# Queries and keys as two float32r parts of 48 and 50 rows, in two halves of the partitions

## The chip, the cores and the metric

One core of a Trainium2 chip (trn2) runs the whole kernel as one launch. The metric is device time in microseconds (us) of one execution; lower is better.

## The reference, cut to what matters

The inputs are `x` and `ctx`, both 8 x 512 x 256 float32. The kernel computes one cross-attention layer with 16 heads of 16 channels, a residual, a layer norm, and an expert layer that picks one of 8 experts by row:

```python
q = layernorm(x) @ Wq.T + bq;  k = ctx @ Wk.T + bk;  v = ctx @ Wv.T + bv      # 16 heads of 16
attn = softmax(q @ k^T)                       # no scale: the scores are large, so q, k need float32 accuracy
x1 = x + layernorm2(attn @ v + layernorm(x)) * gamma + beta
f = layernorm(x1);  e = argmax(f @ gate.T)
out = x1 + f + expert_w[e] @ f
```

The softmax is not scaled, so an error in a score goes straight into an exponent. That is why both versions cut q and k into parts whose products add up to nearly the float32 product.

## The kernel before, in words

The engines are programmed by hand, each with its own instruction list and with semaphores between them. B = 8 batches, S = 512 rows, 4 tiles of 128 rows in a batch, and 16 heads in 4 groups of 4, so there are 32 groups G (`GALL`).

**Phase 1** (lines 1111 to 1183 for TensorE) runs once for each batch n: TensorE makes K (12 float32r matmuls), transposes the normed x, makes V (24 matmuls of 256 columns) and Q (12 matmuls). ScalarE casts the result with its bias to the first bfloat16 part (`high_parts`, L611), VectorE takes the rest (`take_rest`, L793), ScalarE casts that rest to the second part (`middle_part`, L622), and GpSimd subtracts again for the third part (`low_part`, L483). `store_parts` (L332 to L337) writes 3 blocks of q and 4 of k to DRAM, 256 KB each, 7 DMAs for each batch. VectorE's in-order work for a batch is: statistics of the next x (L765, L769), `take_rest` for q of the batch before and k of this one, `xnT_lo` (L846), the norm of the next x (`norm_batch`, four L782), and V with its bias (L855).

**Phase 2** (L1221 to L1246) runs once for each group G. `load_op` (L355 to L362) has brought q and k of four heads back as 96 rows: six blocks of 16 channels, so that one matmul adds the six partial products. For each of the four heads h TensorE works through this list, in this order: a shifted score `st` (L1199; its output is transposed scores minus the row maximum, 99 rows with three more for the parts of the maximum), a score for the maximum `mx` (L1106, for group G + 2), `st`, `mx`, `st`, then `attend` for group G - 1 (L1211, 4 heads side by side in four column strips of the array, real float32), then `mx`, `st`, `mx`. So the cycle seen from `attend` is: attend, mx, st, mx, st (next head), mx, st, mx, st, attend. VectorE reduces every pair of `mx` outputs to maxima (L799, a unit; 8 units for each group; two units have PSUM room). ScalarE turns every `st` output into probabilities (L710, exp; three PSUM banks). The maxima of a group are transposed (L805), cut into three bfloat16 parts by ScalarE and GpSimd (L628, L629, L464, L467, L469), stored to DRAM (`store_shift`, L368) and fetched as three rows of `q_op` (`fetch_shift`, L374). The SP queue issues all of these DMAs in order: `load_op` for G + 3, then `store_shift` and `fetch_shift` for G + 1. Groups 30 and 31 have no `mx`. 

**Phase 3** (L1294 to L1308) is the expert layer, 32 tiles, with 24 float32r matmuls of 512 columns for each tile (L1261). The change does not touch it.

The matmuls of phases 1 and 3 are float32r with 128 rows; those of the scores in phase 2 are bfloat16 with 96 and 99 rows.

Of the kernel before, what the change touches and what calls it, by code (L numbers as in the profile page):

```python
# [25 lines left out]
P = 128  # L26
F32 = mybir.dt.float32
# [6 lines left out]
H = 16  # L34
# [3 lines left out]
Q_STORED, Q_PAIRS = (1, 0, 2), (0, 0, 1)  # L38
K_STORED, K_PAIRS = (2, 0, 1, 0), (1, 2, 0)
Q_BLOCKS, K_BLOCKS = [[stored[start + i] for start in pairs for i in range(2)]  # L40
                      for stored, pairs in ((Q_STORED, Q_PAIRS), (K_STORED, K_PAIRS))]
assert sorted(zip(Q_BLOCKS, K_BLOCKS)) == [(0, 0), (0, 1), (0, 2), (1, 0), (1, 1), (2, 0)]
NBLK = len(Q_BLOCKS)


def xattn_ffn_kernel(nc: bass.Bass, x, ctxT, WqT, bq, WkT, bk, WvT, bv, gamma, beta, gateT, expertT, identity_in, out):
# [9 lines left out]
    ROWS = NBLK * DH  # L56
    SROWS = ROWS + 3
# [3 lines left out]
    with ExitStack() as ctx:  # L61
# [35 lines left out]
        q_op = sb("q_op", [P, H, S], BF16)  # L97
        k_op = sb("k_op", [P, H, S], BF16)
# [6 lines left out]
        shift = sb("shift", [P, 2, 32])  # L105
        recip = sb("recip", [P, 2, DH])
        shift_parts = sb("shift_parts", [P, 2, 3, 32], BF16)
        shift_rest = sb("shift_rest", [P, 2, 32])
# [16 lines left out]
        def over_work(name, shape):  # L125
# [13 lines left out]
            for i, name in enumerate(("wk_lo", "wv_lo", "wq_lo"))]  # L139
# [7 lines left out]
        parts = [take(2 * 3 * KC * S // 2).bitcast(BF16).rearrange("p (q a m s) -> p q a m s", q=2, a=3, m=KC)  # L147
                 for _ in range(2)]
        rest = take(2 * KC * S).rearrange("p (q m s) -> p q m s", q=2, m=KC)
# [4 lines left out]
        q_free, k_free = [t[:, 0:2 * HG, :].rearrange("p h s -> p (h s)").bitcast(F32) for t in (q_op, k_op)]  # L154
# [17 lines left out]
        op_scr = nc.dram_tensor("op_scr", [B, 2, KC, len(K_STORED) * DH, HH * S], BF16, kind="Internal").ap()  # L172
        sh_scr = nc.dram_tensor("sh_scr", [2, 3, P, 32], BF16, kind="Internal").ap()
# [37 lines left out]
        rest_done = [sem("rest_q"), sem("rest_k")]  # L211
        last_copied = [sem("last_copied_q"), sem("last_copied_k")]
        mid_done = [sem("mid_q"), sem("mid_k")]
# [4 lines left out]
        STORES = (len(Q_STORED) * LOADS, len(K_STORED) * LOADS)  # L218

        op_loaded = [sem(f"op_loaded{g}") for g in range(NG)]  # L220
        OP_LOADS = (len(Q_PAIRS) + len(K_PAIRS)) * LOADS
# [3 lines left out]
        shift_set = sem("shift_set")  # L225
        sh_hi = sem("sh_hi")
        sh_rest = sem("sh_rest")
        sh_mid = sem("sh_mid")
# [69 lines left out]

        def for_batches(eng, body):

            body(0)
            with eng.Fori(1, B - 1) as b:
                body(b)
            body(B - 1)

        @block.sync
        def _(sp):
# [24 lines left out]
            def store_parts(n, j, side):  # L332
                sp.wait_ge(lo_done[side], n + 1)
# [46 lines left out]
            with sp.Fori(1, B // 2 - 1) as p:  # L380
                phase1(p)
# [962 lines left out]
```

## Time and profile before

| | |
|---|---|
| time, median of 2 runs | 693.71 us (692.42 to 695.01) |
| span of the profiled execution | 691.7 us |
| TensorE (PE) busy | 655.9 us, 95% |
| VectorE (DVE) busy | 612.6 us, 89% |
| ScalarE (ACT) busy | 424.2 us, 61% |
| GpSimd (POOL) busy | 318.5 us, 46% |
| phase 1, with its end | about 0 to 110 us |
| phase 2 | about 110 to 484 us |
| phase 3 | about 484 to 691 us |

The span is from the first to the last instruction. Nothing around it is recorded for the profiled execution apart; its span lies 2.0 us under the median of the two runs and 0.7 us under the faster of them. A matmul's record is longer than the time that it keeps the array (they are pipelined), so what a matmul costs is read from the distance between the starts of neighbours, not from its length. PEld is the loading of the weights, which may run beside a matmul.

### The profile page before, as it was taken

What the parts mean: (1) busy time and instruction counts of PE and PEld (TensorE: products, weight loads), DVE (VectorE), ACT (ScalarE), POOL (GpSimd) and SP (SyncE); (2) the same over time, 40 slices, a digit from 0 to 9 for tenths busy, and PEclk for the clock granted to TensorE, in tenths of its full rate; (3) what the DMA queues carried; (4) which work ended last, traced back from release to release, by engine and by line L of the source; (5) the groups of instructions that cost most, each with busy time, mean ns of one, the idle gap of its engine ahead of it and who ended that gap; (6) DMA issues with size and microseconds to landing.
All of it is one profiled execution on the core that took longest, in us unless ns stands there. A gap on an engine that the chain in (4) does not pass through costs nothing.

```text
span 691.7 us, 13773 instructions
## 1 busy us (share of the span) xinstructions
PE 655.9 (95%) x3456; PEld 339.6 (49%) x3456; DVE 612.6 (89%) x1167; ACT 424.2 (61%) x860; POOL 318.5 (46%) x459
## 2 busy tenths in 40 slices
PE   5989879999999999999999999987999999999997
PEld 4877742323222222222222222221688888888886
DVE  5999979898989898989898899886899999989987
ACT  5867656777777777777777777788232323233231
POOL 6665644121212121221212121226698888888882
PEclk9999987999999999999999999999999999999999
DMA  8679865323132313132222223501011111111100
GB/s 249 222 249 293 258 184 143 94 51 94 51 95 50 93 50 93 50 85 57 80 63 74 69 64 79 170 3 26 19 44 45 45 45 43 33 45 45 45 31 24
DMA packets 62793, 61.48 MB, mean 89 GB/s; under 512 B 26416, under 2 KB 54320, under 8 KB 62512
## 3 DMA queue, kind: packets, MB, share of 16 engines
q1 hardware_dynamic: 62768, 61.19, 30.3%
q8 instruction: 11, 0.18, 0.1%
q14 instruction: 14, 0.11, 0.1%
HBM read 41.49 MB, written 19.66 MB: 88 GB/s over the span
## 4 chain that ended last, share of the span: by engine, by line
PE 81%; DVE 9%; issue 4%; ACT 2%; DMA 2%; POOL 1%; SPq 1%; DVEq 0%; POOLq 0%; ACTq 0%
PE ps L1261 25%; PE ps L1211 18%; PE ps L1106 17%; PE ps L1199 15%; DVE row_max L799 3%; PE ps L1073 2%; PE ps L1269 2%; PE ps L1254 1%; DMA work<-in_x 1%; ACT work L710 1%; DVE xnT_lo L846 1%; DVE work L793 1%; DVE zT L782 1%; PE ps L1133 1%; DVE bn L765 1%
## 5 line engine op out<-in xcount | busy, mean ns | idle before, releaser
L799 DVE TENSOR_REDUCE row_max<-ps 128x2 f32<-128x1024 f32 x256 | 301.8, 1210 | 39.5 <-PE ps L1106 39.4
L710 ACT ACTIVATE work<-ps 128x512 f32<-128x512 f32 x512 | 271.3, 603 | 84.1 <-PE ps L1199 83.1
L1106 PE MATMUL ps<-k_op,q_op 96*128 96x512 bf16 x512 | 197.1, 392 | 6.8 <-DVE row_max L799 3.5
L1199 PE MATMUL ps<-q_op,k_op 99*128 99x512 bf16 x512 | 193.9, 383 | 7.0 <-ACT work L710 6.3
L1211 PE MATMUL ps<-work,v_aug 128*32 128x512 f32 x1024 | 136.0, 604 | 3.4 <-issue 2.2
L1106 PEld LDWEIGHTS ps<-k_op,q_op 96*128 96x128 bf16 x512 | 49.2, 98 | 165.0 <-DVE row_max L799 114.0
L1261 PE MATMUL ps<-experts_hi,xfT_hi 128*128 128x512 f32 x256 | 105.2, 411 | 0.0
L1261 PE MATMUL ps<-experts_lo,xfT_hi 128*128 128x512 f32 x256 | 100.7, 393 | 0.0
L1261 PE MATMUL ps<-experts_hi,xfT_lo 128*128 128x512 f32 x256 | 100.7, 393 | 0.0
L1199 PEld LDWEIGHTS ps<-q_op,k_op 99*128 99x128 bf16 x512 | 49.7, 98 | 62.8 <-ACT work L710 21.3
L521 POOL TENSOR_TENSOR z_sb<-zt,recip 128x256 f32<-128x256 f32 x32 | 23.8, 745 | 112.1 <-DVE recip L881 112.1
L464 POOL TENSOR_TENSOR shift_rest<-shift,shift_parts 128x32 f32<-128x32 f32 x32 | 7.8, 245 | 145.7 <-ACT shift L629 145.7
L1005 DVE SCALAR_TENSOR_TENSOR k_op<-ps,k_op 128x256 f32<-128x256 f32 x162 | 68.9, 473 | 1.5 <-PE ps L1261 1.4
L738 ACT ACTIVATE work<-ps,k_op 128x256 f32<-128x256 f32 x62 | 26.1, 472 | 60.6 <-PE ps L1261 60.6
L1261 PEld LDWEIGHTS ps<-experts_lo,xfT_hi 128*128 128x128 f32 x256 | 48.0, 188 | 10.5
L1261 PEld LDWEIGHTS ps<-experts_hi,xfT_hi 128*128 128x128 f32 x256 | 48.2, 188 | 8.5
L1261 PEld LDWEIGHTS ps<-experts_hi,xfT_lo 128*128 128x128 f32 x256 | 48.3, 189 | 8.3
L570 POOL TENSOR_TENSOR k_op<-k_op,work 128x256 f32<-128x256 f32 x62 | 45.9, 740 | 6.6 <-POOL k_op L570 2.1
L1211 PEld LDWEIGHTS ps<-work,v_aug 128*32 128x32 f32 x1024 | 20.6, 108 | 57.2 <-ACT work L710 38.8
L728 ACT ACTIVATE work<-ps 128x256 f32<-128x256 f32 x32 | 12.3, 384 | 58.7 <-PE ps L1254 58.7
L483 POOL TENSOR_TENSOR work<-work 128x1024 bf16<-128x1024 f32 x16 | 34.6, 2163 | 28.2 <-ACT work L622 28.2
L878 DVE STREAM_TRANSPOSE zt<-zT 128x256 f32<-128x256 f32 x64 | 38.3, 603 | 0.1
(104 smaller groups left out, 850.9 us busy)
## 6 DMA issues: line engine op xcount, KB each, us to landing
op_scr<-work SPq DMA_DIRECT2D x56, 256.0 KB, 2.6
q_op<-op_scr SPq DMA_DIRECT2D x96, 128.0 KB, 2.6
k_op<-op_scr SPq DMA_DIRECT2D x96, 128.0 KB, 2.7
work<-in_ctxT SPq DMA_DIRECT2D x8, 512.0 KB, 4.7
work<-in_x SPq DMA_DIRECT2D x8, 512.0 KB, 5.5
q_op<-in_x SPq DMA_DIRECT2D x32, 128.0 KB, 2.1
out<-k_op SPq DMA_DIRECT2D x32, 128.0 KB, 1.7
v_all<-in_expertT SPq DMA_DIRECT2D x1, 2048.0 KB, 8.5
```

What stands on the lines that cost most here:

```text
L483: nc.gpsimd.tensor_tensor(parts[j][:, side, 2, :, :], rest[:, side, :, :], parts[j][:, side, 1, :, :], ALU.subtract).then_inc(lo_done[side ...
L521: nc.gpsimd.tensor_tensor(z_sb[:, i, :, :], zt[:, i, :, 0:DH], recip[:, i, :].rearrange("p (c a) -> p c a", a=1).broadcast_to([P, DH, DH]) ...
L570: nc.gpsimd.tensor_tensor((even, result)[e][j], even[j], scaled[j][:, e, :], ALU.add).then_inc(sum_done, 1)
L710: nc.scalar.activation(probs[:, g % 2, h, kt, :], st_bank(TT * (HG * g + h) + kt), ACT.Exp).then_inc(exp_done, 1)
L738: nc.scalar.activation(scaled[j][:, e, :], ps[:, E // 2 - 1, e * D:(e + 1) * D], ACT.Copy, scale=chosen[j][:, MIX + e:MIX + e + 1]).then_i ...
L799: nc.vector.reduce_max(row_max[:, i, 2 * unit:2 * unit + 2], mx_bank(G, unit), AX_X).then_inc(max_done, 1)
L878: nc.vector.transpose(zt[:, i, half, :], zT[:, i, :].rearrange("p (a c) -> p c a", c=DH)[:, half]).then_inc(zt_done, 1)
L1005: nc.vector.scalar_tensor_tensor(total, out_e, chosen[j][:, e:e + 1], total, ALU.mult, ALU.add).then_inc(mix_done, 1)
L1106: ins = nc.tensor.matmul(mx_bank(G, unit)[:, qt % 2, :], q_op[0:ROWS, hd, qt * P:(qt + 1) * P], k_op[0:ROWS, hd, :], start=True, stop=True)
L1199: nc.tensor.matmul(st_bank(n), k_op[0:SROWS, hd, kt * P:(kt + 1) * P], q_op[0:SROWS, hd, :], start=True, stop=True).then_inc(st_ready, 1)
L1211: ins = nc.tensor.matmul(ps[2 * DH * h:2 * DH * (h + 1), ZT_BANK, :], v_aug[:, i, kt, h, :], probs[:, i, h, kt, :], start=(kt == 0), stop= ...
L1261: ins = nc.tensor.matmul(dst, l[:, j, c, :], r[:, c, cols], start=(n == 0), stop=(n == len(passes) - 1))
```

## The change

Q and k are now cut into two float32r parts instead of three bfloat16 parts. Three products (high x high, high x low, low x high) of 16 channels give 48 rows, and two more rows carry the two parts of the maximum (50 rows; the rows of k against them hold -1 now, and ScalarE copies the maximum without changing its sign). Heads of even number lie in partitions 0 to 63, heads of odd number in partitions 64 to 127. The order of TensorE's list is as before, so the `st` and `mx` between two heads' changes work on the same half, and the half changes once for each head.

What goes: `middle_part` (ScalarE) and `low_part` (GpSimd) in phase 1; ScalarE's second copy (L629) and two of GpSimd's three small operations (L464, L467) for each group. What changes in size: 4 stores of 512 KB for each batch in place of 7 of 256 KB; `load_op` has 8 DMAs (rows of 2 KB) in place of 6 (rows of 4 KB), with the same 768 KB; `fetch_shift` has 4 DMAs in place of 3. VectorE's `take_low` has the instruction of `take_rest`, without the waits for the parts of the batch before, and writes the low part itself. For the last batch, GpSimd's `last_low` does what `last_rest` and `low_part` did. SP's loop over phase 1 is written out. Before its first two groups ScalarE waits for the last low parts.

```diff
-Q_STORED, Q_PAIRS = (1, 0, 2), (0, 0, 1)
-K_STORED, K_PAIRS = (2, 0, 1, 0), (1, 2, 0)
+Q_LOADS = ((0, 16, 0), (16, 48, 0))
+K_LOADS = ((0, 32, 0), (32, 48, 0))
...
-    ROWS = NBLK * DH
-    SROWS = ROWS + 3
+    ROWS = 3 * DH
+    SROWS = ROWS + 2
+    HALF = P // 2
+    PAIRS = HG // 2
...
-        q_op = sb("q_op", [P, H, S], BF16)
+        q_op = sb("q_op", [P, H // 2, S], F32R)
...
+        def mx_head(unit):
+            return unit // 2
...
             def store_parts(n, j, side):
-                sp.wait_ge(lo_done[side], n + 1)
-                sp.wait_ge(mid_done[side], n + 1)
-                for i, part in reversed(list(enumerate((Q_STORED, K_STORED)[side]))):
+                sp.wait_ge(lo_done[side], KC * (n + 1))
+                for i in range(2):
...
             def load_op(b, g):
-                for side, dst, pairs in ((0, q_op, Q_PAIRS), (1, k_op, K_PAIRS)):
-                    for i, start in enumerate(pairs):
-                        sp.dma_start(dst[2 * DH * i:2 * DH * (i + 1), HG * g:HG * (g + 1), :],
-                                     op_scr[b, side, m, DH * start:DH * (start + 2), h0 * S:(h0 + HG) * S].rearrange(
-                                         "r (h s) -> r h s", s=S)).then_inc(op_loaded[g], LOADS)
+                for side, dst, loads in ((0, q_op, Q_LOADS), (1, k_op, K_LOADS)):
+                    for par in range(2):
+                        for first, end, start in loads:
+                            sp.dma_start(dst[HALF * par + first:HALF * par + end, PAIRS * g:PAIRS * (g + 1), :].bitcast(F32),
+                                         op_scr[b, side, m, start:start + end - first, :].rearrange(
+                                             "r (h s) -> r h s", s=S)[:, h0 + par:h0 + HG:2, :]).then_inc(op_loaded[g], LOADS)
...
             def low_shift(G, i):
                 pool.wait_ge(sh_hi, G + 1)
-                pool.wait_ge(shift_set, G + 1)
-                nc.gpsimd.tensor_tensor(shift_rest[:, i, :], shift[:, i, :], shift_parts[:, i, 0, :],
-                                        ALU.subtract).then_inc(sh_rest, 1)
...
+                nc.gpsimd.tensor_tensor(shift_parts[:, i, 1, :], maxT[:, i, :], shift_parts[:, i, 0, :].bitcast(F32),
                                         ALU.subtract).then_inc(sh_lo, 1)
...
-            def low_part(n, j, side):
-                pool.wait_ge(mid_done[side], n + 1)
-                pool.wait_ge(rest_done[side], KC * (n + 1))
-                nc.gpsimd.tensor_tensor(parts[j][:, side, 2, :, :], rest[:, side, :, :], parts[j][:, side, 1, :, :],
-                                        ALU.subtract).then_inc(lo_done[side], 1)
...
-            def middle_part(n, j, side):
-                act.wait_ge(rest_done[side], KC * (n + 1))
-                nc.scalar.activation(parts[j][:, side, 1, :, :], rest[:, side, :, :], ACT.Copy).then_inc(mid_done[side], 1)
...
-                hd = HG * g + h
-                ins = nc.tensor.matmul(mx_bank(G, unit)[:, qt % 2, :], q_op[0:ROWS, hd, qt * P:(qt + 1) * P], k_op[0:ROWS, hd, :],
+                head = mx_head(unit)
+                rows = slice(HALF * (head % 2), HALF * (head % 2) + ROWS)
+                pair = PAIRS * g + head // 2
+                ins = nc.tensor.matmul(mx_bank(G, unit)[:, qt % 2, :], q_op[rows, pair, qt * P:(qt + 1) * P], k_op[rows, pair, :],
                                        start=True, stop=True)
...
-                nc.tensor.matmul(st_bank(n), k_op[0:SROWS, hd, kt * P:(kt + 1) * P], q_op[0:SROWS, hd, :],
+                rows = slice(HALF * (h % 2), HALF * (h % 2) + SROWS)
+                pair = PAIRS * g + h // 2
+                nc.tensor.matmul(st_bank(n), k_op[rows, pair, kt * P:(kt + 1) * P], q_op[rows, pair, :],
                                  start=True, stop=True).then_inc(st_ready, 1)
```

## Rows read from the trace of the kernel before

**Rows 1.** The page: busy us, share of the span and instructions of two engines.
```profile
PE 655.9 (95%) x3456; PEld 339.6 (49%) x3456; DVE 612.6 (89%) x1167; ACT 424.2 (61%) x860; POOL 318.5 (46%) x459
```

**Rows 2.** Stretches: length, busy us by engine, granted clock, DMA share, GB/s.
```profile
51.00:69.00 18.00, 16.59 (x103) 14.40 (x101) 17.88 (x38) 13.63 (x19) 10.66 (x6) 1.00 0.89 286
...
300.00:400.00 100.00, 98.71 (x550) 29.22 (x552) 90.91 (x105) 77.11 (x165) 21.67 (x53) 1.00 0.25 66
...
560.00:600.00 40.00, 40.00 (x195) 32.95 (x194) 36.31 (x121) 12.44 (x32) 34.02 (x46) 1.00 0.14 43
```

**Rows 3.** Groups of instructions: shapes, count, busy us, mean ns, idle before, releasers.
```profile
L799 DVE TENSOR_REDUCE row_max<-ps 128x2 f32<-128x1024 f32 x256 | 301.8, 1210 | 39.5 <-PE ps L1106 39.4
...
L1106 PE MATMUL ps<-k_op,q_op 96*128 96x512 bf16 x512 | 197.1, 392 | 6.8 <-DVE row_max L799 3.5 <-ACT work L617 1.3 <-DVE work L793 1.2
L1199 PE MATMUL ps<-q_op,k_op 99*128 99x512 bf16 x512 | 193.9, 383 | 7.0 <-ACT work L710 6.3 <-DMA q_op<-sh_scr 0.4
L1211 PE MATMUL ps<-work,v_aug 128*32 128x512 f32 x1024 | 136.0, 604 | 3.4 <-issue 2.2
...
L1106 PEld LDWEIGHTS ps<-k_op,q_op 96*128 96x128 bf16 x512 | 49.2, 98 | 165.0 <-DVE row_max L799 114.0 <-issue 12.6 <-ACT work L617 1.8
...
L1261 PEld LDWEIGHTS ps<-experts_hi,xfT_hi 128*128 128x128 f32 x256 | 48.2, 188 | 8.5
```

**Rows 4.** Timeline of phase 2: start us, length us, engine, line, operation.
```profile
300.23 1.07 PE L1211 MATMUL ps<-work,v_aug 128*32 128x512 f32 x8
...
301.23 0.39 PE L1106 MATMUL ps<-k_op,q_op 96*128 96x512 bf16 x1
...
301.46 0.38 PE L1199 MATMUL ps<-q_op,k_op 99*128 99x512 bf16 x1
301.46 0.10 PEld L1106 LDWEIGHTS ps<-k_op,q_op 96*128 96x128 bf16 x1
...
302.77 0.38 PE L1199 MATMUL ps<-q_op,k_op 99*128 99x512 bf16 x1
...
303.08 1.07 PE L1211 MATMUL ps<-work,v_aug 128*32 128x512 f32 x8
303.11 1.83 SPq L374 DMA_DIRECT2D q_op<-sh_scr  x3
...
304.08 0.39 PE L1106 MATMUL ps<-k_op,q_op 96*128 96x512 bf16 x1
...
311.82 1.06 PE L1211 MATMUL ps<-work,v_aug 128*32 128x512 f32 x8
```

**Rows 5.** Timeline of phase 3, TensorE alone: float32r matmuls behind two transposes.
```profile
561.45 0.48 PE L1261 MATMUL ps<-experts_hi,xfT_hi 128*128 128x512 f32 x1
561.76 0.39 PE L1261 MATMUL ps<-experts_hi,xfT_lo 128*128 128x512 f32 x1
561.99 0.39 PE L1261 MATMUL ps<-experts_lo,xfT_hi 128*128 128x512 f32 x1
```

**Rows 6.** Timeline of phase 1, VectorE (two batches' norms) and GpSimd.
```profile
49.20 3.75 DVE L782 TENSOR_SCALAR work<-work,mv,rstd 128x256 f32<-128x256 f32 x4
...
59.75 3.78 DVE L782 TENSOR_SCALAR zT<-work,mv,rstd 128x256 f32<-128x256 f32 x4
...
50.33 2.15 POOL L483 TENSOR_TENSOR work<-work 128x1024 bf16<-128x1024 f32 x1 [0.40 <-ACT work L622]
```

**Rows 7.** The line of the norm: count, shortest/median/longest in ns.
```profile
L782 DVE TENSOR_SCALAR work<-work,mv,rstd x16: 400/406/2297, 10.3 to 73.7; 128x256 f32<-128x256 f32 x16
```

**Rows 8.** Timeline of phase 1, TensorE: the end of V, the start of Q.
```profile
57.76 0.28 PE L1073 MATMUL ps<-wv_lo,experts_hi 128*128 128x256 f32 x1
59.07 0.47 PE L1073 MATMUL ps<-xnT_hi,wq_hi 128*128 128x512 f32 x1 [1.03 <-issue]
```

**Rows 9.** DMA issues: count, KB each, median us from issue to landing.
```profile
op_scr<-work SPq DMA_DIRECT2D x56, 256.0 KB, 2.6
...
work<-in_x SPq DMA_DIRECT2D x8, 512.0 KB, 5.5
```

More of the change, by code:

```diff
@@ L146, in xattn_ffn_kernel @@
         off[0] = 8192
[L147 to L149 removed]
+        parts = [over_work(f"parts{j}", [4 * KC, S]).rearrange("p (q a m) s -> p q a m s", q=2, a=2)
+                 for j in range(2)]
+        whole = [ctx_in[0], x_in[0].rearrange("p t d -> p (t d)").rearrange("p (m s) -> p m s", m=KC)]
         probs = work[:, :].rearrange("p (g h k q) -> p g h k q", g=2, h=HG, k=TT)
[L154 removed]
+        q_free, k_free = [nc.alloc_sbuf_tensor_at(name, [P, 8 * D], F32, offset=at)[:, :]
+                          for name, at in (("q_free", q_offset), ("k_free", k_offset))]
         x_res = [q_free[:, i * D:(i + 1) * D] for i in (0, 1)]
@@ L379, in _ @@
             phase1(0)
-            with sp.Fori(1, B // 2 - 1) as p:
+            for p in range(1, B // 2 - 1):
                 phase1(p)
             for side in range(2):
-                sp.wait_ge(op_stored[side][0], STORES[side])
+                sp.wait_ge(op_stored[side][0], STORES)
+            sp.wait_ge(ones_set, 2 * NG)
             load_op(0, 0)
@@ L496, in phase1 @@
                         low_ctx(n + 1, 1 - j, p + j)
-                    if not (known(n) and n == 0):
-                        low_part(n - 1, 1 - j, 0)
                     if known(n) and n == B - 1:
-                        last_rest(1)
-                    low_part(n, j, 1)
+                        last_low(1)
             phase1(0)
@@ L507, in _ @@
             low_shift(0, 0)
[L508 to L509 removed]
+            last_low(0)
             pool.wait_ge(bias_v_in, LOADS)
@@ L662, in phase1 @@
                         take_std(n + 1, 1 - j)
-                    if not (known(n) and n == 0):
-                        middle_part(n - 1, 1 - j, 0)
-                    middle_part(n, j, 1)
                     act.wait_ge(xn_done, n + 1)
@@ L678, in _ @@
             high_shift(0, 0)
-            middle_part(B - 1, 1, 0)
             def e_take_std(r, n=2):
@@ L702, in phase2 @@
                             act.wait_ge(st_ready, n + 1)
-                            if h == 0 and kt == 0 and known(G) and G == 1:
+                            if h == 0 and kt == 0 and known(G) and G < 2:
                                 for side in range(2):
-                                    for j in range(2):
-                                        act.wait_ge(op_stored[side][j], STORES[side] * (B // 2))
+                                    act.wait_ge(lo_done[side], KC * B)
+                                    for j in range(2 * G):
+                                        act.wait_ge(op_stored[side][j], STORES * (B // 2))
                             if h == 0 and kt == 0 and not (known(G) and G < 2):
```

106 lines of the change are left out of this document (46 added, 60 removed).

## The prediction

> **What bounds the kernel now.** I read the page's busy shares first [rows 1]: TensorE 95%, VectorE 89%. Both are averages, so next come the stretches [rows 2]. Phase 1 (51 to 69 us) has VectorE at 17.88 of 18 us, with the DMA engines at 0.89. Phase 2 (300 to 400 us) has TensorE at 98.7 and VectorE at 90.9 of 100 us, clock 1.00. Phase 3 is not touched. So two questions decide: what VectorE does in phase 1, and what a head costs TensorE in phase 2.
>
> Phase 2 is read from starts [rows 4]. From attend to the first `mx` 1.00 us (300.23 to 301.23); that `mx` to its `st` 0.23; six more distances of 0.218 up to the last `st` (301.46 to 302.77, 1.31); last `st` to the next attend 0.31. Together 2.85 us for a head, 11.40 for a group. The group takes 11.59 (300.23 to 311.82), so 0.19 are stalls, and waits of the matmuls themselves are 6.8 and 7.0 us in the whole run [rows 3]. TensorE is the bound. VectorE is close behind: 90.91 us in 100 is 10.54 for a group, only 1.05 less. Whatever TensorE loses goes straight into the time; of what it gains VectorE lets through a part.
>
> Phase 1 repeats every 10.55 us: the norm's four instructions start at 49.20 and again at 59.75 [rows 6]. They take 3.75 us, though the median of one is 0.406 and the longest 2.297 us [rows 7], so one of four is held, until GpSimd's `low_part` is through (50.33 + 2.15 = 52.48, and 49.20 + 3.75 = 52.95). TensorE is not the bound here: 1.03 us before Q it waits [rows 8].
>
> **Phase 1, step by step.** `low_part` goes (two of 2.15 us for each batch), and with it what holds the norm. Four norms unheld take some 4 x 0.36 = 1.45, so VectorE's chain falls by 2.3, to about 8.3 us. That isn't what the batch falls to, since two others are late next. TensorE: 10.55 less the 1.1 without matmul before Q (57.88 to 59.07) is 9.45. DMA: 0.89 of 10.55 is 9.4 us; bytes go from 7 x 256 + 2 x 512 = 2816 KB to 4 x 512 + 1024 = 3072 KB (1.09), so 10.25 if bytes set it; the rows of a store are twice as long and half as many, so 9.4 or less if their number does. A batch then takes 9.45 to 10.25; I take 9.75, as TensorE's order and a DMA queue that is nearly full seldom fit without a gap. Seven norms follow a `low_part`: 7 x 0.8 = **-5.6 us** (ends: -7.7 and -2). ScalarE's `middle_part` and the waits of `take_rest` cost nothing now (they lie beside VectorE's chain) and give nothing. A load of x lands in 5.5 us [rows 9] and is issued a batch ahead, so it stays covered, with four stores ahead of it instead of seven.
>
> **Phase 2, the matmul.** Float32r against bfloat16: neighbouring float32r matmuls start 0.23 apart (561.76 to 561.99) [rows 5], bfloat16 0.218 [rows 4]. Their weights take 188 ns against 98 [rows 3]; beside a running matmul that is hidden (301.46: load and matmul start together), but behind a change of the array's division it is not. Behind the two transposes the first distance is 0.31 (561.45 to 561.76), that is 0.08 more; behind attend in bfloat16 it is 0.23, 0.01 more. A head then costs 1.00 + 0.31 + 6 x 0.23 + 0.32 = 3.01 us if nothing overlaps. That 48 rows cost what 128 do I take from the bfloat16 rows, which have 96 and 99 and run at the stream of 512 columns.
>
> **Phase 2, the halves.** Once for each head the half changes, between the `mx` behind `st` 3 and the next head's `st` 0. Those two use different rows of the array and different PSUM banks. That strips of the array work at one time is seen in attend: eight records, 604 ns each [rows 3], and all of them in 1.07 us [rows 4]. These are column strips; row strips appear nowhere in the trace. A gain of nothing (0) and of a whole distance (0.23) are the ends. I take 0.23, nearest to what attend does, where the eight come as one block: 2.78 us a head, 11.12 a group. The row strips have a page of the Trainium skill behind them: "TensorE: Matmul & The Clock Gate", section "The mechanism" (Part 3), lets matmuls of different row groups start some 4 ns apart; by it the saving is the whole distance, no run here shows it yet.
>
> VectorE then has 10.54 busy against 11.12, and its two units of PSUM must smooth one head with 2 x 0.6 us of extra work. Stalls are 0.19 now; I take 0.3. So 11.42, 0.17 less, in the 29 groups with both `mx` and attend: **-5 us** (ends: -13.6 with no stalls at all; none overlapping, below). Groups 30 and 31 have no `mx`: the dearer load behind attend costs 8 x 0.08 = **+0.6**.
>
> **Queues.** On SP the three more DMAs for each group (two in `load_op`, one in `fetch_shift`) are 3 x 0.61 us (1.83 for three at 303.11) [rows 4] in a queue that has under 6 of 11.59 us of issues. Only `fetch_shift` is near a deadline: 0.61 more on it, but two GpSimd operations and one of ScalarE less ahead of it, at some 0.3 us each. `st` waits for that fetch for 0.4 us in the run now [rows 3]. So nothing in the steady state. For group 0, `load_op` stands ahead of the fetch: up to 1.8 us later, with VectorE busy on group 1 meanwhile; if that cover is gone, all of it. I take +0.3, and -0.3 for the last group's chain. The eight fills of ones are off the path.
>
> **Sum.** 691.7 - 5.6 - 5 + 0.6 = 681.7 for the profiled execution. It lies 2.0 under the median of the runs, so **684 us** on that scale. The own range of this case: 679 to 688.
>
> **Rivals.**
> *The halves never overlap* (the change doesn't bring two halves to work at one time). 3.01 x 4 = 12.04, VectorE's stalls nearly gone, 12.1 with the rest: +0.5 x 29 = +15. 691.7 - 5.6 + 15 + 0.6 = 701.7, on the median's scale 704; with phase 1 giving only 2 and a group at 12.2, 710. This is the case on the other side; it decides as soon as the saving at the half's change is under (3.01 - 2.85) = 0.16 us, less the 0.05 that phase 1 pays for each of 116 heads, so about 0.11. For it: no row strip in this trace. Against: attend. 0.22.
> *Half of it*: the load for `st` 0 starts only with the `mx` before it and the matmul follows some 0.1 behind. 2.89 us a head, 11.7 a group with stalls, +3: 692. For it: in all rows a load starts with the matmul ahead of it, not earlier [rows 4]. 0.16.
> *Loads that don't hide in the same half.* Six more loads exposed at 0.08: 6 x 0.08 x 116 = +56, with the forecast's other terms about 740. Against it: at 301.46 a load on the same rows runs beside a matmul [rows 4], and TensorE is full in phase 3 with 188 ns loads [rows 2, 3]. 0.05. The same section of the Trainium skill's page says that LDWEIGHTS overlaps matmuls in flight only when the row group differs; the trace disagrees with this as a general rule (301.46).
> *More than the change overlaps*: the load behind attend is hidden too, 2.70 us a head, 10.8 a group; VectorE at 10.54 takes over with stalls, 11.1: -0.5 x 29 = -14, so 674. For it: the other half is free then. Against: behind attend nothing is ever loaded early (1.00 us each time, though the `mx` had its room). 0.10.
> *The clock falls* in phase 2, because half of the rows carry no work: 1.00 now [rows 2]; each per cent of the 370 us at half clock costs several us, over 720. No row speaks for it. 0.05.
>
> **How the numbers follow.** Forecast 0.42, half 0.16, no overlap 0.22, more 0.10, loads 0.05, clock 0.05. The range holds the forecast, half and nearly all of no overlap: 676 to 708. Left out: loads, clock, most of "more", the tail of no overlap, together 0.2. Two per cent is what a measurement tells from no change: below 679.8 or above 707.6. Faster by over 2%: "more" and the low end of the forecast (0.06), 0.16. Slower by over 2%: loads, clock and about a third of no overlap, 0.18. Within: 0.66.
>
> **What would show it.** In the changed profile: no norm over 0.5 us in phase 1 and a period of 9.5 to 10.2; neighbouring `st` and `mx` 0.23 apart within a half; 0.31 behind attend; at the change of half two matmuls with (nearly) the same start, where no overlap shows 0.23; a group of 11.4 us, attend to attend. TensorE's busy share tells nothing of it. I am wrong if the period of phase 1 stays over 10.4 with the norms unheld (then DMA or ScalarE took over), if 64-row strips cost more to change from and to attend than 1.00 and 0.32, or if VectorE's waits grow while TensorE idles.

## The result

The changed kernel takes 739.44 us (median of 737.07 and 741.81) against 693.71 us: a ratio of 1.0646, interval 1.0587 to 1.0705, so 6.5% slower. The prediction, 684 us with a range of 676 to 708, was wrong, and on the wrong side. The profiled execution has a span of 735.3 us against 691.7, so 43.6 us have to be found.

The first view is the page of the changed kernel: the clock granted to TensorE in 40 slices of 18.4 us, and the groups of phase 2 (columns as in [rows 3]).

```profile
PEclk9999955699976999999999999975599999999999
L776 DVE TENSOR_REDUCE row_max<-ps 128x2 f32<-128x1024 f32 x256 | 302.6, 1210 | 75.6 <-PE ps L1085 74.7
L688 ACT ACTIVATE work<-ps 128x512 f32<-128x512 f32 x512 | 274.6, 601 | 134.2 <-PE ps L1179 134.0
L1179 PE MATMUL ps<-q_op,k_op 50*128 50x512 f32 x512 | 214.8, 488 | 15.5 <-ACT work L688 12.3
L1179 PEld LDWEIGHTS ps<-q_op,k_op 50*128 50x128 f32 x512 | 93.0, 208 | 73.7 <-ACT work L688 55.9
```

The same page of the kernel before has, for ScalarE's exp and for the weight load of `st`:

```profile
L710 ACT ACTIVATE work<-ps 128x512 f32<-128x512 f32 x512 | 271.3, 603 | 84.1 <-PE ps L1199 83.1
L1199 PEld LDWEIGHTS ps<-q_op,k_op 99*128 99x128 bf16 x512 | 49.7, 98 | 62.8 <-ACT work L710 21.3
```

Two things stand out. In three places the clock row has fives and sixes; before, the clock was low only from about 100 to 114 us. And the matmuls of `st` now wait longer for ScalarE's exp: 12.3 us at the matmul and 55.9 at its weight load, against 6.3 [rows 3] and 21.3 before.

The stretches say what each phase does (start:end, length, then busy time of PE, PEld, DVE, ACT, POOL, the granted clock, the DMA engines' share, GB/s). First three stretches, one in phase 1 and one in each of the two low places at the ends of phase 2; then two groups of phase 2, each from one store of the shift to the next (an interval, below):

```profile
51.00:69.00 18.00, 18.00 (x111) 15.84 (x111) 15.99 (x41) 10.69 (x16) 4.79 (x2) 1.00 0.96 342
121.00:138.00 17.00, 17.00 (x64) 6.41 (x56) 8.07 (x9) 7.55 (x16) 0.65 (x2) 0.50 0.14 34
486.00:530.00 44.00, 41.80 (x139) 11.88 (x140) 19.18 (x26) 22.43 (x43) 18.09 (x20) 0.50 0.05 13
...
217.08:235.04 17.96, 17.77 (x72) 6.38 (x64) 10.89 (x14) 8.88 (x20) 2.00 (x4) 0.55 0.18 47
320.29:332.29 12.00, 11.34 (x72) 4.80 (x64) 10.53 (x13) 8.94 (x20) 2.00 (x4) 1.00 0.24 64
```

The same view of the kernel before, for its first interval in phase 2 and for a usual one:

```profile
103.50:113.67 10.17, 9.16 (x20) 1.95 (x21) 9.89 (x10) 4.26 (x7) 7.63 (x8) 0.50 0.69 202
301.42:313.01 11.59, 11.51 (x65) 3.42 (x64) 10.54 (x13) 8.98 (x19) 2.49 (x6) 1.00 0.27 71
```

Phase 1 went in kind as forecast: TensorE is busy 18.00 of 18 us, VectorE has fallen from 17.88 [rows 2] to 15.99, and the DMA engines are at 0.96. The norm runs unheld, four instructions in 1.38 us, and comes every 9.28 us (10.55 before [rows 6]), as the timeline of the changed kernel shows (start, duration):

```profile
47.38 1.38 DVE L760 TENSOR_SCALAR work<-work,mv,rstd 128x256 f32<-128x256 f32 x4
56.66 1.38 DVE L760 TENSOR_SCALAR zT<-work,mv,rstd 128x256 f32<-128x256 f32 x4
```

Phase 2 is where the time went. Its stores of the shift mark 31 intervals in each trace. The whole difference divides at them so:

| stretch | before | after | difference |
|---|---|---|---|
| start to the first shift store | 103.5 | 97.2 | -6.3 |
| 24 intervals in which after has the full clock | 280.7 | 292.4 | +11.8 |
| 7 intervals in which it has not | 83.3 | 104.8 | +21.5 |
| last shift store to the end | 224.2 | 240.8 | +16.6 |

The last row is also the clock: from the last store, at 494.47, the clock is 0.50 until 530 us, 35.5 us long, and half of 35.5 is 17.8. At full clock an interval is 11.8 / 24 = 0.49 us longer than before (12.00 against 11.59 in the rows above, and 12.65 against 12.08 for every fourth). If the other 7 have that part too, it is 3.4 of their 21.5, and 18 are the clock's. So some 35 us come from a halved clock (18 and 16.6), some 15 from groups that are longer even at full clock, and phase 1 gives 6.3 back.

What TensorE does in a group at full clock is a timeline of the changed kernel, from one attend to the next:

```profile
301.15 1.07 PE L1191 MATMUL ps<-work,v_aug 128*32 128x512 f32 x8
302.15 0.50 PE L1085 MATMUL ps<-k_op,q_op 48*128 48x512 f32 x1
302.16 0.73 PE L1179 MATMUL ps<-q_op,k_op 50*128 50x512 f32 x2
302.50 0.62 PE L1085 MATMUL ps<-k_op,q_op 48*128 48x512 f32 x2
302.73 0.39 PE L1179 MATMUL ps<-q_op,k_op 50*128 50x512 f32 x1
302.92 0.60 ACT L688 ACTIVATE work<-ps 128x512 f32<-128x512 f32 x1 [1.04 <-PE ps L1179]
302.96 0.39 PE L1085 MATMUL ps<-k_op,q_op 48*128 48x512 f32 x1
303.16 2.35 DVE L776 TENSOR_REDUCE row_max<-ps 128x2 f32<-128x1024 f32 x2 [0.82 <-PE ps L1085]
303.57 0.18 PEld L1179 LDWEIGHTS ps<-q_op,k_op 50*128 50x128 f32 x1 [0.65 <-ACT work L688]
303.57 0.49 PE L1179 MATMUL ps<-q_op,k_op 50*128 50x512 f32 x1 [0.22 <-ACT work L688]
304.24 1.07 PE L1191 MATMUL ps<-work,v_aug 128*32 128x512 f32 x8 [0.18 <-ACT zT L671]
```

Seven matmuls start between 302.15 and 302.96, in 0.81 us; one after the other, with the measured distances of float32r (0.34 and five of 0.23, from e2 below), they would need 1.5. Behind attend the order of the program is `mx`, `st` 3, `mx`, all in one half of the rows, and only then `st` 0 in the other. The `st` at 302.16, 0.01 behind the `mx`, can only be that of the other half: it has overtaken two. (The exp of `st` 3 starts at 302.92, behind the end of the second of the two `st` in that line, 302.16 + 0.73 = 302.89, not behind the first.) The Trainium skill ("TensorE: Matmul & The Clock Gate", Part 3, "The mechanism") lets row strips start some 4 ns apart, and 302.15 and 302.16 come close to that; it also says that matmuls keep the order of the program in start and end, and this trace disagrees.

But then the eighth matmul waits. It is `st` 2, which needs a PSUM bank that the exp of `st` 3 gives back; that exp could not start before 302.92, as its `st` had stood behind attend. TensorE starts nothing between 302.96 and 303.57. VectorE in turn stood idle for 0.82 us, as the `mx` had come late as well, and then has 2.35 us of maxima to do. This head took 3.09 us, of which 0.18 is attend's own wait for ScalarE's copy of its last output, once in a group. The last head of the same group took 3.20; there the wait is VectorE's, the second of two `mx` starting at 311.99 instead of some 0.23 behind 311.50.

### The profile page after: what moved, and what is told of

The parts are those of the page before. It is cut to its first block, busy times and chain, and to the rows that moved or that the text cites. A ratio compares the mean times of both kernels' runs of the same rounds, so it can differ in the third digit from the quotient of the medians.

```text
span 735.3 us, 13580 instructions
## 1 busy us (share of the span) xinstructions
PE 697.6 (95%) x3456; PEld 404.9 (55%) x3456; DVE 599.1 (81%) x1167; ACT 407.2 (55%) x812; POOL 269.0 (37%) x383
## 4 chain that ended last, share of the span: by engine, by line
PE 67%; DVE 15%; issue 10%; ACT 4%; DMA 2%; SPq 2%; DVEq 0%; POOL 0%; POOLq 0%; ACTq 0%
PE ps L1241 23%; PE ps L1191 13%; PE ps L1085 10%; PE ps L1179 10%; DVE row_max L776 9%; PE ps L1050 5%; DVE zt L855 4%; ACT work L688 3%; PE ps L1112 2%; PE ps L1249 1%; DMA work<-in_x 1%; PE ps L1234 1%; PE ps L1117 1%; PE ps L1129 1%; SPq L374 1%
## 5 line engine op out<-in xcount | busy, mean ns | idle before, releaser
L1179 PE MATMUL ps<-q_op,k_op 50*128 50x512 f32 x512 | 214.8, 488 | 15.5 <-ACT work L688 12.3
L1085 PE MATMUL ps<-k_op,q_op 48*128 48x512 f32 x512 | 201.3, 474 | 5.9 <-DVE row_max L776 2.7
L1085 PEld LDWEIGHTS ps<-k_op,q_op 48*128 48x128 f32 x512 | 98.1, 206 | 148.0 <-DVE row_max L776 104.5
L1191 PE MATMUL ps<-work,v_aug 128*32 128x512 f32 x1024 | 155.6, 685 | 3.3 <-ACT zT L671 3.2
L1179 PEld LDWEIGHTS ps<-q_op,k_op 50*128 50x128 f32 x512 | 93.0, 208 | 73.7 <-ACT work L688 55.9
L507 POOL TENSOR_TENSOR z_sb<-zt,recip 128x256 f32<-128x256 f32 x32 | 25.9, 808 | 142.9 <-DVE recip L858 142.9
L465 POOL TENSOR_TENSOR shift_parts<-maxT,shift_parts 128x32 fp32r<-128x32 f32 x32 | 8.1, 252 | 172.2 <-ACT shift_parts L610 172.2
L982 DVE SCALAR_TENSOR_TENSOR k_free<-ps,k_free 128x256 f32<-128x256 f32 x162 | 69.0, 474 | 1.5 <-PE ps L1241 1.4
L716 ACT ACTIVATE work<-ps,k_free 128x256 f32<-128x256 f32 x62 | 26.0, 471 | 60.6 <-PE ps L1241 60.6
L1241 PEld LDWEIGHTS ps<-experts_lo,xfT_hi 128*128 128x128 f32 x256 | 48.0, 188 | 10.5
L556 POOL TENSOR_TENSOR k_free<-k_free,work 128x256 f32<-128x256 f32 x62 | 45.6, 736 | 6.6 <-POOL k_free L556 2.1
L706 ACT ACTIVATE work<-ps 128x256 f32<-128x256 f32 x32 | 12.3, 384 | 59.2 <-PE ps L1234 59.2
L461 POOL TENSOR_TENSOR experts_hi<-work,experts_hi 128x1024 fp32r<-128x1024 f32 x7 | 16.8, 2394 | 46.2 <-ACT experts_hi L616 46.2
```

The costliest lines, as they stand in the source:

```text
L507: nc.gpsimd.tensor_tensor(z_sb[:, i, :, :], zt[:, i, :, 0:DH], recip[:, i, :].rearrange("p (c a) -> p c a", a=1).broadcast_to([P, DH, DH]) ...
L556: nc.gpsimd.tensor_tensor((even, result)[e][j], even[j], scaled[j][:, e, :], ALU.add).then_inc(sum_done, 1)
L716: nc.scalar.activation(scaled[j][:, e, :], ps[:, E // 2 - 1, e * D:(e + 1) * D], ACT.Copy, scale=chosen[j][:, MIX + e:MIX + e + 1]).then_i ...
L982: nc.vector.scalar_tensor_tensor(total, out_e, chosen[j][:, e:e + 1], total, ALU.mult, ALU.add).then_inc(mix_done, 1)
L1085: ins = nc.tensor.matmul(mx_bank(G, unit)[:, qt % 2, :], q_op[rows, pair, qt * P:(qt + 1) * P], k_op[rows, pair, :], start=True, stop=True)
L1179: nc.tensor.matmul(st_bank(n), k_op[rows, pair, kt * P:(kt + 1) * P], q_op[rows, pair, :], start=True, stop=True).then_inc(st_ready, 1)
```

## The experiments

Three questions: what halved the clock, what sets a group at full clock, and what the parts are worth. A group's time is read at full clock unless said otherwise.

### What halves the clock

**e1: all heads in one half.** Every `mx` reads the first 48 rows, every `st` the first 50.

```diff
-                rows = slice(HALF * (head % 2), HALF * (head % 2) + ROWS)
+                rows = slice(0, ROWS)
...
-                rows = slice(HALF * (h % 2), HALF * (h % 2) + SROWS)
+                rows = slice(0, SROWS)
```

> All score and maximum matmuls use the lower half (partitions 0 to 49), so the odd heads' scores are computed from the even heads' rows; every instruction, its size and its order stay. Two theories of the half clock. Idle rows: a float32r matmul on 48 or 50 of 128 rows does not keep the clock up; then this kernel, with only one half ever at work, is no better than the changed one: mean clock under 0.92, 740 us or more. Waiting: the clock falls because the halves overlap and TensorE then waits for the exps; then this kernel (no overlap, neighbours 0.23 us apart, 3.0 us a head) keeps a clock of 0.98 or more and takes 700 to 706 us.

**e2: all rows at work.** The same serial order, but each matmul runs over 112 or 114 rows: the other half's rows are in it too, so that an output adds up the scores of two heads. The rows between the halves hold zeros in q (fills of q and k, not shown in the cut, see to that).

```diff
-                rows = slice(HALF * (head % 2), HALF * (head % 2) + ROWS)
+                rows = slice(0, HALF + ROWS)
...
-                rows = slice(HALF * (h % 2), HALF * (h % 2) + SROWS)
+                rows = slice(0, HALF + SROWS)
```

> The same float32r matmuls take all rows, 0 to 111 and 0 to 113: each adds up the scores of an even and an odd head (another computation, the same number, order and columns of matmuls), and nothing can overlap. Rows 48 to 63 of q are zeroed once in phase 1 for that. Idle rows: clock 0.98 or more, about 3.0 us a head, 700 to 706 us. Waiting: the same. If float32r by itself, and not its rows, keeps the clock low, it stays under 0.93 and 735 us or more.

e1 took 1015.27 us (ratio 1.4621, 1.4555 to 1.4687), e2 715.66 us (1.0306, 1.0262 to 1.0351). The stretch of a group in e1:

```profile
150.15:172.44 22.29, 22.29 (x66) 10.64 (x64) 11.07 (x12) 10.05 (x19) 1.99 (x4) 0.50 0.14 38
```

and in e2, with the first three matmuls behind an attend from its timeline:

```profile
323.63:335.92 12.29, 12.29 (x68) 6.39 (x64) 10.72 (x13) 8.86 (x20) 2.01 (x4) 1.00 0.24 68
...
324.31 0.50 PE L1089 MATMUL ps<-k_op,q_op 112*128 112x512 f32 x1
324.65 0.39 PE L1183 MATMUL ps<-q_op,k_op 114*128 114x512 f32 x1
324.89 0.39 PE L1089 MATMUL ps<-k_op,q_op 112*128 112x512 f32 x1
```

The two kernels have the same matmuls in number, order, type and columns. TensorE is busy in all of 22.29 us of e1, and in all of 12.29 us of e2; the clock is 0.50 in the one and 1.00 in the other. A busy TensorE with 48 and 50 rows at work did not get the full clock; with 112 and 114 it did. In e1 the clock was 0.50 from 94 to 807 us and rose only when the last `st` (803 us) was through. e2 also prices the serial float32r head: 0.34 behind attend, some 0.235 for each further distance, 12.29 a group.

The fall at the end of phase 1 is not the change's own: it is there with 96 and 99 rows (100.2 to 113.9 us before) and in e2 (97 to 114 us). What differs is how long it lasts: 13.7 us before, 17 in e2, 47.8 in the changed kernel (93.4 to 141.2). The end of phase 2 is another matter. There the kernel before kept the full clock though TensorE was little busy; the changed one, about as busy, lost it at 486 and had it back at 530, behind its last `st` (523.6). One stretch of the kernel before, then one of the changed kernel:

```profile
454.00:460.00 6.00, 4.42 (x26) 1.29 (x23) 4.39 (x7) 5.28 (x8) 1.35 (x2) 1.00 0.07 6
480.00:486.00 6.00, 4.40 (x27) 1.65 (x26) 4.87 (x7) 5.16 (x8) 1.15 (x3) 0.99 0.05 8
```

In all, the clock was low for 116 us of the changed kernel between 93 and 530 us, and for 17 us of e2 in the same phases.

**e9: few rows in bfloat16.** Is that float32r? Here the kernel before, in its own type, reads only part of its rows; the scores are then two of six blocks of products.

```diff
-... q_op[0:ROWS, hd, qt * P:(qt + 1) * P], k_op[0:ROWS, hd, :],
+... q_op[64:ROWS, hd, qt * P:(qt + 1) * P], k_op[64:ROWS, hd, :],
...
-... k_op[0:SROWS, hd, kt * P:(kt + 1) * P], q_op[0:SROWS, hd, :],
+... k_op[64:SROWS, hd, kt * P:(kt + 1) * P], q_op[64:SROWS, hd, :],
```

> The kernel before (bfloat16), with mx reading rows 64 to 96 and st rows 64 to 99 only: two of the six blocks of products and the shift's rows, so the scores are only part of the products. It has the same instructions, waits and DMAs as before; only the rows at work are 32 and 35 instead of 96 and 99. Theory 'few rows hold the clock down, whatever the type': granted clock 0.50 through phase 2, a group of 22 us or more, some 1010 us in all, as in e1. Rival 'only float32r with few rows does it': clock 1.00 in phase 2, groups of 11.6 us, 690 to 698 us.

It took 1085.95 us (1.5618, 1.5508 to 1.5729). A group of it, and two neighbouring matmuls:

```profile
162.41:187.03 24.62, 24.62 (x65) 3.98 (x64) 11.11 (x13) 10.26 (x19) 2.48 (x6) 0.50 0.14 34
...
313.08 0.60 PE L1199 MATMUL ps<-q_op,k_op 35*128 35x512 bf16 x1
313.61 0.60 PE L1106 MATMUL ps<-k_op,q_op 32*128 32x512 bf16 x1
```

The clock was 0.50 from 102 us, at the start of phase 2, to 880 us; the last `st` started at 873.6. So it isn't the type: few rows at work hold the clock down in bfloat16 as well. Against the kernel before, with its 11.56, nothing has changed but the rows that are read. The 1010 us that I expected were too few, since neighbouring bfloat16 matmuls start 0.53 apart here and not twice 0.218. At the same half clock those of 96 and 99 rows in the kernel before start 0.42 apart:

```profile
112.22 0.63 PE L1199 MATMUL ps<-q_op,k_op 99*128 99x512 bf16 x1
112.64 0.63 PE L1106 MATMUL ps<-k_op,q_op 96*128 96x512 bf16 x1
```

Why few rows cost 0.1 more than that is open.

### Which half the maximum's matmuls use

**e3: `mx` in the other half.** Neighbouring `mx` and `st` then lie in different halves.

```diff
-            return unit // 2
+            return unit // 2 ^ 1
```

> Neighbouring score and maximum matmuls lie in opposite halves (the maximum of head h runs as that of its neighbour). Head by exps: in the changed kernel a head takes 2.85 us because the last score before attend waits for the exp of the first score behind it, and that one starts 0.35 us behind attend, in the same half as a maximum. Here both start at once, so the head should shorten by 0.23 to some 2.62 to 2.7 us at full clock, a group to 10.8 to 11.2. If the halves' order doesn't matter, it stays at 12.0. Clock: idle rows says better than the changed kernel (both halves at work more often), waiting says no better.

Its median is 696.11 us beside 695.53 for the kernel before, single runs from 684.31 to 704.14; in that order their mean clocks were 0.960 (684.31) and 0.924 (704.14), so no interval is given. A group of the run at 695.12:

```profile
301.82:312.85 11.03, 10.61 (x72) 4.33 (x64) 10.47 (x13) 8.98 (x20) 2.01 (x4) 1.00 0.27 77
```

11.03 is below the kernel before (11.59) and close to VectorE's 10.47. With the two halves in turn nearly every matmul can run beside its neighbour, and there was no fall of the clock in the middle of phase 2. It fell all the same at 94 to 128, at 432 to 439 and at 446 to 487 us, which takes back what the shorter groups gain, and a late load of the shift, queued behind the 2 MB of the experts' weights, cost 3.56 us once:

```profile
434.43 0.79 PE L1179 MATMUL ps<-q_op,k_op 50*128 50x512 f32 x1 [3.56 <-DMA q_op<-sh_scr]
```

**e7: e3 with the experts' load issued earlier**, behind the fetch of group 28, so that the later ones aren't behind it.

```diff
-                if known(b) and b == B - 1:
-                    sp.wait_ge(v_aug_done, NG * (B - 1))
-                    sp.dma_start(experts, ...)
...
+                    if known(G) and G == GALL - NG:
+                        sp.wait_ge(v_aug_done, NG * (B - 1))
+                        sp.dma_start(experts, ...)
```

> Only the move of the expert weights' DMA, on the kernel with neighbours in opposite halves; no matmul added. There a fetch of a shift lands 3.6 us late behind the 2 MB of weights. If that gap counts by itself, it gives 3 to 5 us, 689 to 693; the half clock at both changes of phase stays (mean clock 0.94 to 0.95).

692.10 us (0.9956, 0.9918 to 0.9994), at the edge of no difference. The last three groups took 11.34, 11.19 and 12.55 instead of 11.3, 16.37 and 12.39 us. The clock still falls at both ends of phase 2; the mean is 0.95.

**e5 and e6: matmuls of 128 rows put in** where the clock falls, at the two ends of phase 2, in the changed kernel (e5) and in e3 (e6). They write to banks that are overwritten afterwards. Both also have e7's move.

```diff
+            def full_rows(bank, times=1):
+                for _ in range(times):
+                    nc.tensor.matmul(ps[:, bank, :], wv_hi[:, 0, 0:P], xfT_hi[...], start=True, stop=True)
...
+                            if known(G) and G == 0 and second:
+                                full_rows(6)
```

> The changed kernel with 128-row float32r matmuls added whose result nobody reads: one ahead of each of group 0's eight units of maxima, two behind each of group 1's, one for each unit in group 0's turn of phase 2, one for each head without maxima at the end (7); and the expert weights' DMA is issued behind the fetch of the first shift of the last batch instead of ahead of it. If rows at work set the clock, the half clock goes from both changes of phase (94 to 142 and 486 to 530 us) and mean clock rises from 0.92 to 0.97 or more; what stays against before is 12.0 us a group instead of 11.6, so 693 to 703 us. If the clock falls because of what the groups themselves do, it stays near 0.92 and 735 us.

> The same additions on the kernel with neighbours in opposite halves, whose groups take 11.03 us. Rows at work: clock 0.98 or more, half clock gone from 95 to 129 and 445 to 487 us, which gives back some 7 and 16 us: 665 to 675 us, faster than both kernels. Otherwise 690 or more.

They made it worse: e5 751.5 us (1.0832, 1.0777 to 1.0888), against 739.44 for the changed kernel; e6 705.37 us (1.0173, 1.01 to 1.0245), against 692.10 for e7. I had expected 693 to 703 and 665 to 675, with mean clocks of at least 0.97 and 0.98; in no run were they over 0.93 and 0.95. The second interval of e5:

```profile
114.26:141.27 27.01, 27.01 (x62) 13.71 (x65) 12.31 (x12) 12.08 (x23) 0.51 (x2) 0.50 0.13 32
```

With 14.31 in the changed kernel, this interval grew by 12.7 us. The added matmuls did not bring the clock back there (it was down from 95 to 153 us, in the changed kernel from 93 to 141), and they ran at the half clock. So these two runs do not bear out the simple reading that some full rows among the others are enough; how many, and where, would hold the clock is not known. One thing they show beside it: in e5 the clock stayed at 1.00 from 153 to 470 us, through the same groups in which the changed kernel lost it twice. So what the groups themselves do doesn't settle those two falls.

### What sets a group at full clock

**e4: `st` 3 ahead of `mx` behind attend**, so that its exp comes sooner.

```diff
-                            mx(h, 1, 0)
                             st(h, 3)
+                            mx(h, 1, 0)
```

> The changed kernel with one swap in each head: behind attend the score comes first, then the two maximum matmuls. Head by exps: the first exp comes 0.23 us earlier, so a head takes 2.62 to 2.7 us at full clock instead of 2.85, a group 10.8 to 11.3 instead of 12.0; VectorE (10.54 us for a group) is next. If TensorE itself set the 2.85, it stays. The time then depends on the clock: waiting expects a better one, idle rows the same 0.90 to 0.93.

**e10: exp over 256 of 512 columns**, attend reading those twice. **e11: maxima over 256 of 512 keys.** **e12: both.** TensorE's work is the same in all three.

```diff
-... activation(probs[:, g % 2, h, kt, :], st_bank(...), ACT.Exp)
+... activation(probs[:, g % 2, h, kt, 0:S // 2], st_bank(...)[:, 0:S // 2], ACT.Exp)
...
-... reduce_max(row_max[:, i, at:at + 2], mx_bank(G, unit), AX_X)
+... reduce_max(row_max[:, i, at:at + 2], mx_bank(G, unit)[:, :, 0:S // 2], AX_X)
```

> The changed kernel, with ScalarE's exp on 256 of the 512 columns, and attend reading those 256 columns twice: TensorE, VectorE and the DMAs keep all their work, the probabilities are those of one half of the queries. Theory 'the chain over ScalarE sets the head' (attend, mx, st 3, its exp, which frees the bank of the next head's st 2, attend): an exp falls from 0.57 to about 0.35, a head from 2.85 to about 2.65, and a group at full clock from 11.97 to between 11.1 and 11.4 (VectorE's 10.5 and its waits are then the bound). Rival 'TensorE's matmuls or VectorE's maxima set it': the group stays between 11.8 and 12.0. The time itself depends on how long the clock is halved: 712 to 740.

> The changed kernel, with VectorE's row maxima taken over 256 of the 512 keys (so the shift is the maximum of half a row); TensorE, ScalarE and the DMAs keep all their work. VectorE's 8 maxima of a group fall from 1.21 to some 0.67 us each, its busy time of a group from 10.5 to about 6.2. Theory 'two chains, over ScalarE and over VectorE, take turns in setting the head, so that easing one gives little': the group at full clock falls from 11.97 to between 11.4 and 11.8, as with the halved exp (11.62). Rival 'VectorE is the bound that is left': 10.9 or less. Rival 'VectorE has no part in it': 11.9 to 12.0.

> The changed kernel with both the exp and the row maxima on 256 of 512 columns, so that TensorE waits for neither: what its own work takes for a group. If a head's seven overlapping matmuls save what the trace shows (seven starts in 0.81 us), a head takes 1.00 for attend and 0.35 + 0.81 + 0.1 + 0.3, 2.4 to 2.6 us, and a group 9.8 to 10.6 at full clock. Rival 'the overlap is only the single one of the prediction': 2.78 us a head, 11.1 or more a group. Theory 'the chains set the changed kernel's 11.97': this run is clearly below both e10 (11.62) and e11.

e4 took 715.55 us (1.0305, 1.0262 to 1.0348), e10 716.08 (1.0299, 1.0121 to 1.0476), e11 717.73 and e12 689.95 (one run each, beside 693.68 for the kernel before). The times hold different amounts of half clock, so the groups are what is compared: one of e4, e10, e11 and e12 in this order, each from its own trace.

```profile
208.53:220.19 11.66, 11.32 (x71) 4.99 (x64) 10.45 (x14) 9.07 (x20) 2.01 (x4) 1.00 0.23 60
```
```profile
264.44:276.06 11.62, 11.26 (x68) 5.00 (x64) 10.40 (x13) 5.87 (x19) 2.00 (x4) 1.00 0.26 72
```
```profile
264.95:276.57 11.62, 10.60 (x72) 4.12 (x64) 6.47 (x13) 8.87 (x20) 2.01 (x4) 1.00 0.28 73
```
```profile
242.31:253.15 10.84, 10.63 (x68) 4.16 (x64) 6.50 (x13) 5.74 (x19) 2.01 (x4) 1.00 0.23 63
```

Against the 12.00 of the changed kernel, the halved exp and the halved maxima bring 0.38 us each, alone; together they bring 1.16. Neither is the bound by itself: as soon as one is quicker, the other holds TensorE. (For e10 I had expected 11.1 to 11.4, too much for one of two.) e10's wait is VectorE's: an `mx` whose bank the maxima give back late, in the longest head of its group (3.26 us):

```profile
269.10 0.50 PE L1085 MATMUL ps<-k_op,q_op 48*128 48x512 f32 x1 [0.17 <-DVE row_max L776]
```

It starts 0.56 behind the `mx` ahead of it. e11's wait is ScalarE's (25.9 us in the run at the matmuls of `st` against 12.3 in the changed kernel). e4's expectation, 10.8 to 11.3, missed for the same reason: it eased ScalarE's part alone (5.3 us of waits at the matmuls of `st` for 12.3), and those of `mx` for the maxima rose from 2.7 to 7.7. e12 is close to TensorE's own time. A head of it, from attend to attend 2.64 us:

```profile
321.02 1.06 PE L1191 MATMUL ps<-work,v_aug 128*32 128x512 f32 x8
322.02 0.50 PE L1085 MATMUL ps<-k_op,q_op 48*128 48x512 f32 x1
322.03 0.72 PE L1179 MATMUL ps<-q_op,k_op 50*128 50x512 f32 x2
322.37 0.62 PE L1085 MATMUL ps<-k_op,q_op 48*128 48x512 f32 x2
322.61 0.39 PE L1179 MATMUL ps<-q_op,k_op 50*128 50x512 f32 x1
322.84 0.39 PE L1085 MATMUL ps<-k_op,q_op 48*128 48x512 f32 x1
323.23 0.50 PE L1179 MATMUL ps<-q_op,k_op 50*128 50x512 f32 x1
323.66 1.06 PE L1191 MATMUL ps<-work,v_aug 128*32 128x512 f32 x8
```

My expectation for e12, 9.8 to 10.6, was a little low. The Trainium skill's page "TensorEngine Tiling (Array Packing)", "PSUM Bottleneck", warns that tiling the array doesn't speed up what empties PSUM, and that this may become the bound; 10.84 against 12.00 is that rule in this kernel.

### Phase 1 without the change

**e8: the kernel before, with `low_part` in four instructions of 256 columns** for one of 1024, so that VectorE can come in between.

```diff
-                nc.gpsimd.tensor_tensor(parts[j][:, side, 2, :, :], rest[:, side, :, :], parts[j][:, side, 1, :, :],
-                                        ALU.subtract).then_inc(lo_done[side], 1)
+                for m in range(KC):
+                    for c in range(2):
+                        cols = slice(c * S // 2, (c + 1) * S // 2)
+                        ins = nc.gpsimd.tensor_tensor(parts[j][:, side, 2, m, cols], rest[:, side, m, cols], parts[j][:, side, 1, m, cols],
+                                                      ALU.subtract)
+                ins.then_inc(lo_done[side], 1)
```

> The kernel before, with one edit: GpSimd's low_part is issued as four instructions of 256 columns instead of one of 1024. Hold theory of phase 1: the norm on VectorE is held only while a GpSimd instruction runs, so it is held 0.5 us instead of 2.2; a batch falls from 10.55 to 9.5 to 9.9 us and the kernel to 686 to 690 us. If what holds the norm is the wait for all of low_part, or if TensorE or DMA takes over at once, nothing changes (692 to 696).

688.52 us (0.992, 0.9893 to 0.9947). Of all versions it beats both kernels most clearly. Its first shift store comes at 96.86 us (103.50 before, 97.20 changed), its groups take the 11.56 of before, and only its first interval is at half clock. Its timeline around one norm:

```profile
54.63 5.31 POOL L486 TENSOR_TENSOR work<-work 128x256 bf16<-128x256 f32 x8 [1.88 <-ACT work L626]
55.85 2.92 DVE L786 TENSOR_SCALAR zT<-work,mv,rstd 128x256 f32<-128x256 f32 x4
```

Beside the short GpSimd instructions the norm's four take 2.92 us, not 3.75 [rows 6] and not yet 1.38. So all that phase 1 gained by the change can be had without it, and phase 2 left alone. The gain of 0.8% is clear of no difference, but below the 2% from which a version is called faster here.

## Why the prediction was wrong, point by point

Two steps failed. The sum took the clock of phase 2 as 1.00, and it took 0.3 us a group for the stalls. The first is the larger.

**Phase 1: right in mechanism, its total partly by luck.** Forecast -5.6, measured -6.3 to the first shift store. The batch takes 9.28, not 9.75, and less than the lower bound of 9.45: TensorE's order and a DMA queue at 0.96 did fit without a gap. That bound was misread: 57.88 to 59.07 is 1.19 us, not 1.1, which makes it 9.36. The bound of 10.25, if bytes set it, did not apply: bytes move at 342 GB/s against 286 [rows 2]. And six norms, not seven, are held in the trace of the kernel before; the third starts 1.8 us later in the changed kernel (28.81 against 27.02), the last 5.6 earlier (75.24 against 80.87). So a larger gain on fewer batches, less a loss at the start, came out near the forecast. e8 shows the cause given, GpSimd's long instruction beside the norm, at work alone.

**The price of a float32r matmul: right.** 0.23 between neighbours as taken from phase 3, 0.34 behind attend for the forecast 0.31, a group of 12.29 for the rival's 12.1 when nothing overlaps (e2). Weight loads of 195 and 192 ns (the means of `mx` and `st` in e2) are hidden on the same rows. So the rival "loads that don't hide in the same half" is out, though its time, about 740, is the one that was measured; that is chance.

**The halves: the overlap was larger than forecast.** The step said once for each head, 0.23, 2.78 us a head. Matmuls of the other half overtake, and TensorE's own head is 2.64 (e12). That is nearer to the rival "more than the change overlaps" with its 2.70, though not by the load behind attend: that first distance (302.15 to 302.50) is still exposed.

**The stalls: this step failed.** I took 0.3 us a group for all that VectorE and ScalarE would hold up. Measured at full clock: 12.00 in the changed kernel against 10.84 in e12, so 1.16 us. I had counted VectorE's busy time and nothing for the chain through PSUM: attend, 0.34 to `st` 3, its exp, its bank for `st` 2, attend. While TensorE works in series its own work covers these waits; what the overlap takes from TensorE's work comes back as waits. Two chains of nearly the same length can't be seen in busy shares: each is far from full (8.9 and 10.5 of 12.00 us), and easing one leaves the other. The step "VectorE lets through a part" had the right direction and a quarter of the size.

**The clock: the larger step that failed; the rival at 0.05 came true.** The sum took the clock of phase 2 as 1.00, as before. "The clock falls in phase 2, because half of the rows carry no work" was listed with "no row speaks for it". It costs some 35 us, of a difference of 43.6: 18 in phase 2 and 16.6 behind it. e1, e2 and e9 show that the rows at work decide whether a busy TensorE has the full clock, and not its busy time or the type. In the changed kernel, where two halves often run together, the clock stayed in most of phase 2; it was down at the start and the end of it and in two places in the middle (213 to 233 and 414 to 418 us). That rows at work are what keeps it down at the two ends of the changed kernel too is argued, from e2, which has the same type and order and stays down for 17 us; e5 and e6 did not bring it back with added full rows. The trace of before did hold a hint that I passed over: the place where phase 2 starts, 103.50 to 113.67, was at 0.50 there too, with 9.16 of 10.17 us busy.

**Groups 30 and 31, the queues:** the +0.6 and the ±0.3 lie in stretches at half clock, and can't be told apart there. In the full-clock groups with both `mx` and attend nothing waits for the shift's load, as forecast; the one wait, 0.56 us at 475.61, is in the last groups.

**The balance without the clock** is worked out, not measured: 31 intervals at 0.49 more (11.8 over 24) are +15, less 6.3, about +9 us, some 1.3%. So even then the forecast gain would have been missing. That this sum (703) is near the rival "the halves never overlap" (704) is chance: they do overlap.

What stays open: why the clock fell at 213 and 414 us in this execution and not in the groups between, which look alike in the windows, nor in e5; why added full rows did not help; and whether some order of work in the two halves keeps it through the change of phase.

## What to carry to other kernels

A matmul on half the rows is not free because its columns cost the same: weigh the rows at work against the clock, and look in the trace for places where it is low already: here one of 13.7 us became one of 47.8. Before an overlap on TensorE is priced, walk the chain through the PSUM banks (matmul, reader, bank back, next matmul) for each reader, and halve the readers' work in an experiment, one and then both, to see how much of the gain they will let through. And when only one part of a change carries the gain, look for that part's cause alone: here one GpSimd instruction cut in four made the kernel 0.8% faster, and the whole change made it 6.5% slower.

## What the runs showed of the hardware

- The granted clock stayed at 0.50 with TensorE busy in 22.29 of 22.29 us when its matmuls used 48 and 50 rows, and in 24.62 of 24.62 us with 32 and 35 rows in bfloat16; it was 1.00, with TensorE busy in 12.29 of 12.29 us, in the same order with 112 and 114 rows.
- At the half clock neighbouring bfloat16 matmuls on few rows start 0.53 apart (313.08 to 313.61), more than twice the 0.218 at full clock [rows 4]; with 96 and 99 rows they start 0.42 apart at the half clock (112.22 to 112.64).
- Matmuls in different halves of the rows start 0.01 us apart and leave the order of the program: 302.15 and 302.16, seven in 0.81 us.
- One GpSimd instruction of 2.15 us holds a VectorE instruction of 0.41 us until it is through [rows 6, 7]; beside ones of 0.66 us (5.31 for eight) the four instructions took 2.92 us, with none 1.38.
